# The gate's check ahead of its last products, Sigmoid for its exponential, and further expert jobs in the pairs' pipeline

**Profile.** One profiled execution on the slowest core, in us unless ns is written; L12 is line 12 of the kernel. 1 busy time (PEld: TensorE's weight loads), 2 busy tenths in 40 slices (PEclk: granted clock), 3 DMA queues, 4 the chain that ended last, 5 costly groups with the idle time before them and its releaser, 6 DMA issues. The chain is left out here.

```text
span 1462.8 us, 39104 instructions
## 1 busy us (share of the span) xinstructions
PE 1310.2 (90%) x15512; PEld 693.5 (47%) x15512; DVE 1070.1 (73%) x510; ACT 1019.3 (70%) x1444; POOL 22.9 (2%) x20
## 2 busy tenths in 40 slices
PE   4999999999998899999999999499999986599996
PEld 3555555555554455555555554254464552344443
DVE  3999999999999899999999999523523674411101
ACT  2999999999999899999999999011202770132221
POOL 2000000000000000000000000001100000000000
PEclk8999999999999999999999999799999998699998
DMA  6444444444444444445444443040003001989960
GB/s 242 148 147 137 156 151 147 137 153 153 142 143 148 118 152 147 136 154 153 141 144 150 151 140 115 2 166 29 30 0 113 4 2 63 346 333 396 396 253 16
DMA packets 101234, 214.06 MB, mean 146 GB/s; under 512 B 9646, under 2 KB 10158, under 8 KB 101180
## 3 DMA queue, kind: packets, MB, share of 16 engines
q1 hardware_dynamic: 101180, 213.32, 43.8%
HBM read 212.76 MB, written 0.52 MB: 146 GB/s over the span
## 5 line engine op out<-in xcount | busy, mean ns | idle before, releaser
L452 DVE TENSOR_TENSOR rk<-rk,probs 128x4096 f32<-128x4096 f32 x196 | 867.4, 4426 | 22.1 <-ACT probs L339 15.1
L339 ACT ACTIVATE probs<-sc_three,bias 128x1536 f32<-128x1536 f32 x392 | 606.6, 1547 | 0.0
L524 PE MATMUL sc_one<-qt,kt 32*128 32x256 f32 x1572 | 446.9, 403 | 51.2 <-ACT probs L337 47.1
L524 PE MATMUL sc_three<-qt,kt 32*128 32x256 f32 x4716 | 452.4, 403 | 0.0
L554 PE MATMUL acc<-probs,nat 128*32 128x256 f32 x6272 | 421.5, 386 | 7.9 <-DVE raw L469 6.3
L524 PEld LDWEIGHTS sc_one<-qt,kt 32*128 32x128 f32 x1572 | 262.8, 185 | 236.7 <-ACT probs L337 215.2
L524 PEld LDWEIGHTS sc_three<-qt,kt 32*128 32x128 f32 x4716 | 278.5, 185 | 0.0
L337 ACT ACTIVATE probs<-sc_one,bias 128x512 f32<-128x512 f32 x392 | 271.8, 693 | 8.9 <-PE sc_three L524 8.7
L554 PEld LDWEIGHTS acc<-probs,nat 128*32 128x32 f32 x6272 | 164.2, 109 | 206.8 <-issue 130.7
L805 ACT ACTIVATE rk<-b_bank,brk_c 128x512 f32<-128x512 f32 x16 | 11.0, 685 | 111.7 <-PE b_bank L1047 111.7
L348 ACT ACTIVATE x_junk<-msk 128x256 f32<-128x256 int32 x198 | 84.3, 426 | 0.0
(11 more groups left out here) (249 smaller groups left out, 886.4 us busy)
## 6 DMA issues: line engine op xcount, KB each, us to landing
kt<-in_ctx_k SPq DMA_DIRECT2D x196, 256.0 KB, 2.7
nat<-in_ctx_v SPq DMA_DIRECT2D x196, 256.0 KB, 3.0
w<-in_w SPq DMA_DIRECT2D x16, 2048.0 KB, 17.9
msk<-in_mask_c SPq DMA_DIRECT2D x66, 384.0 KB, 3.0
rk<-in_w SPq DMA_DIRECT2D x8, 2048.0 KB, 15.9
wr<-in_w SPq DMA_DIRECT2D x4, 2048.0 KB, 12.5
past<-in_w SPq DMA_DIRECT2D x4, 2048.0 KB, 16.6
past<-in_past_t SPq DMA_DIRECT2D x1, 2048.0 KB, 17.3
```

Source lines behind the costliest of these rows:

```text
L339: act.activation(probs[:, u % SLOTS, 1:HG], three[:, u % 2], ACT.Exp, bias=bias[:, 1, at]).then_inc(S["exp"], 1)
L452: dve.tensor_tensor(into, into, probs[:, u % SLOTS:u % SLOTS + 2], ALU.add).then_inc(S["den"], 1)
L524: return pe.matmul(out, keys[rows], qt[rows, of], start=True, stop=True, tile_position=(HD * j, 0))
```

**Old kernel.**

- time, median of 3 runs: 1466.82 us (1465.28 to 1470.36)
- the profiled execution's own time: 1464.73 us
- its span in the profile: 1462.8 us
- TensorE (PE) matmul busy: 1310.2 us, 90%
- VectorE (DVE) busy: 1070.1 us, 73%
- ScalarE (ACT) busy: 1019.3 us, 70%
- mean granted TensorE clock: 0.97 of full speed

**Reference program.**

```python
# end of the recursive attention
gate = sigmoid(concat([output, recursive_output], -1) @ Wg + bg)
output = output * (1.0 - gate) + recursive_output * gate
# experts: x is the normalised residual
probs = softmax(x @ gate_w.T)
top2_p, top2_i = top_k(probs, 2)
w = top2_p / max(top2_p.sum(-1), 1e-10)
all_out = gelu(x @ w1[e] + b1[e]) @ w2[e] + b2[e]      # for every expert e
moe = w[:, 0] * all_out[top2_i[:, 0]] + w[:, 1] * all_out[top2_i[:, 1]]
x = residual + clip(x + moe, -100, 100)
```

**Change tried.**

- The gate is computed by ScalarE's Sigmoid instead of Exp, and VectorE's add of one and reciprocal are gone.
- The one product of the check (`few` with `ones`) is issued ahead of the second half of the gate's products.
- The router's weights `gw` and the biases `b1` are kept from the start and loaded during self-attention.
- The bias products into `down` and one of the counting products stand behind the first expert product of pair 0.
- A further job's tokens are picked, gathered and turned back during the job (or the last pair) before it; the scatter of a job runs within the next one; the last scatter stands in the branch that ends the list. The first of the jobs is prepared even where none is wanted.

```diff
             sp.wait_ge(S["pmm"], 16)
             sp.dma_start(past[:, :, half:], pastv[1][:, :, half:]).then_inc(S["past_hi"], 16)
+            sp.dma_start(gw[:], a["gate_t"].rearrange("(t p) e -> p t e", p=P)).then_inc(gate_in, 16)
+            sp.dma_start(b1[:], a["b1_c"]).then_inc(gate_in, 16)
...
                 act.wait_ge(S["gmm"], m + 1)
-                act.activation(gate[m], z_ps[:, m], ACT.Exp, scale=-1.0).then_inc(S["ez"], 1)
+                act.activation(gate[m], z_ps[:, m], ACT.Sigmoid).then_inc(S["ez"], 1)
...
                 dve.wait_ge(S["ez"], m + 1)
-                link(dve.tensor_scalar(gate[m], gate[m], 1.0, None, ALU.add))
-                link(dve.reciprocal(gate[m], gate[m]))
                 link(dve.tensor_tensor(diff[:, m], diff[:, m], gate[m], ALU.mult))
...
             gate_inputs().then_inc(S["rT"], 1)
-            gate_products(range(CT, 2 * CT))
             pe.wait_ge(S["okrow"], 5)
             pe.matmul(bank[0:1, 6, 0:1], few[:, 3:4], ones[:, 0:1], start=True, stop=True).then_inc(S["oksum"], 1)
+            gate_products(range(CT, 2 * CT))
             pe.wait_ge(S["flag"], 1)
...
         def _(sp):
-            sp.dma_start(gw[:], a["gate_t"].rearrange("(t p) e -> p t e", p=P)).then_inc(S["gate_in"], 16)
-            sp.dma_start(b1[:], a["b1_c"]).then_inc(S["b_in"], 16)
             sp.dma_start(b2[:], a["b2"]).then_inc(S["b_in"], 16)
...
                 with act.If(wanted(act, n)):
                     job = PAIRS + n
                     e = expert_of(act, n)
-                    own_tokens(job, job % 2)
                     raw_half(job)
+                    if n + 1 < MORE:
+                        own_tokens(job + 1, (job + 1) % 2)
                     gelu(job, [(slice(0, P), bass.ds(e, 1))])
...
+            pick_further(0)
+            raw_half(PAIRS - 1)
+            back(PAIRS)
 
             def further(n):
                 if n == MORE:
+                    dve.wait_ge(S["scattered"], PAIRS + n)
                     return
                 with dve.If(wanted(dve, n)):
                     job = PAIRS + n
...
+                    if n + 1 < MORE:
+                        pick_further(n + 1)
                     raw_half(job)
-                    dve.wait_ge(S["scattered"], job + 1)
+                    if n + 1 < MORE:
+                        back(job + 1)
                     further(n + 1)
                 with dve.Else():
-                    dve.nop()
+                    dve.wait_ge(S["scattered"], PAIRS + n)
 
             further(0)
-            dve.wait_ge(S["scattered"], PAIRS)
...
+            def ahead(job):
+
+                done = PICKS * min(job + 1, PAIRS) + 2 * QT * max(0, job + 1 - PAIRS)
+                half = PICKS // 2 if job + 1 < PAIRS else QT
+                gather(job + 1, (job + 1) % 2, done + half)
+                pe.wait_ge(S["from"], job + 1)
+                back(job + 1, (job + 1) % 2, done + 2 * half)
+
             gather(0, 0, PICKS // 2)
             back(0, 0, PICKS)
-            pe.wait_ge(S["b_in"], 32)
-            pe.wait_ge(S["shE"], 1)
-            for m in range(QT):
-                pe.matmul(down[:, m], share_t[:, m * P:(m + 1) * P], b2[:], start=True, stop=True,
-                          skip_group_check=True)
-            pe.wait_ge(S["over"], 1)
-            pe.matmul(small[0:VE, C_COUNT + 1:C_COUNT + 2], before[0:VE, 0:VE], over[:, 0:1], start=True, stop=True)\
-              .then_inc(S["counted"], 1)
-
             for i in range(PAIRS):
                 pe.wait_ge(w1_in[i % 2], 32 * (i // 2 + 1))
                 first_product(i, halves_of(i, w1))
                 if i == 0:
+                    pe.wait_ge(S["over"], 1)
+                    pe.matmul(small[0:VE, C_COUNT + 1:C_COUNT + 2], before[0:VE, 0:VE], over[:, 0:1], start=True,
+                              stop=True).then_inc(S["counted"], 1)
+                    pe.wait_ge(S["b_in"], 16)
+                    pe.wait_ge(S["shE"], 1)
+                    for m in range(QT):
+                        pe.matmul(down[:, m], share_t[:, m * P:(m + 1) * P], b2[:], start=True, stop=True,
+                                  skip_group_check=True)
                     pe.wait_ge(S["over"], 3)
...
-                if i + 1 < PAIRS:
-                    gather(i + 1, (i + 1) % 2, PICKS * (i + 1) + PICKS // 2)
-                    pe.wait_ge(S["from"], i + 1)
-                    back(i + 1, (i + 1) % 2, PICKS * (i + 2))
+                ahead(i)
                 turn(i, 0)
...
-            scatter(PAIRS - 1)
 
             def further(n):
                 if n == MORE:
+                    scatter(PAIRS + n - 1)
                     return
                 with pe.If(wanted(pe, n)):
                     job = PAIRS + n
                     every = slice(0, P)
-                    picks = PICKS * PAIRS + 2 * QT * n
-                    gather(job, job % 2, picks + QT)
-                    back(job, job % 2, picks + 2 * QT)
-                    pe.wait_ge(S["from"], job + 1)
                     pe.wait_ge(x_in[n % 2], 32 * (n // 2 + 1))
                     first_product(job, [(every, w1[2 + n % 2])])
+                    if n + 1 < MORE:
+                        ahead(job)
                     turn(job, 0)
+                    scatter(job - 1)
+                    if n + 1 < MORE:
+                        pe.wait_ge(S["from"], job + 2)
                     turn(job, 1)
                     second_product(job, [(every, w2[2 + n % 2])])
-                    scatter(job)
                     further(n + 1)
                 with pe.Else():
-                    pe.nop()
+                    scatter(PAIRS + n - 1)
```

More of the change, by code:

```diff
@@ L91, in build @@
         rk = keep.sb("rk", [P, CT, NP * SP_])
+        gw = keep.sb("gw", [P, CT, NE])
+        b1 = keep.sb("b1", [P, NE, FT])
         past_ready = sem("past_ready")
+        gate_in = sem("gate_in")
         w1_in = [sem(f"w1_in{b}") for b in range(2)]
@@ L97, in build @@
         with ExitStack() as mem:
-            self_attention(nc, Buffers(nc, mem), sem, a, ident, ones, xres, wr, past, rk, past_ready, w1_in, w2_in)
+            self_attention(nc, Buffers(nc, mem), sem, a, ident, ones, xres, wr, past, rk, past_ready, w1_in, w2_in, gw, b1, gate_in)
         with ExitStack() as mem:
-            experts(nc, Buffers(nc, mem), sem, a, ident, ones, xres, out, wr, past, rk, w1_in, w2_in)
+            experts(nc, Buffers(nc, mem), sem, a, ident, ones, xres, out, wr, past, rk, w1_in, w2_in, gw, b1, gate_in)
 class Buffers:
@@ L650, in _, with self_attention @@
             last.then_inc(S["proj"], 1)
-def self_attention(nc, mem, sem, a, ident, ones, xres, wr, past, rk, past_ready, w1_in, w2_in):
+def self_attention(nc, mem, sem, a, ident, ones, xres, wr, past, rk, past_ready, w1_in, w2_in, gw, b1, gate_in):
     KT = NP * SP_ // P
@@ L1231, in _, with experts @@
             pe.nop().then_inc(S["left"], 1)
-def experts(nc, mem, sem, a, ident, ones, xres, out, wr, past, rk, w1_in, w2_in):
+def experts(nc, mem, sem, a, ident, ones, xres, out, wr, past, rk, w1_in, w2_in, gw, b1, gate_in):
     HALF = P // 2
@@ L1245, in experts @@
     ht = mem.sb("c_ht", [P, CT, SQ])
-    gw = mem.sb("gw", [P, CT, NE])
-    b1 = mem.sb("b1", [P, NE, FT])
     b2 = mem.sb("b2", [NE, D])
@@ L1287, in experts @@
     S = {n: sem("c_" + n) for n in (
-        "gate_in", "b_in", "iota", "dv", "hT", "hE", "logit", "nmax", "p", "share", "chosen", "counted", "over",
+        "b_in", "iota", "dv", "hT", "hE", "logit", "nmax", "p", "share", "chosen", "counted", "over",
         "extra", "sel", "gathered", "backed", "mine", "from", "y_out", "scattered", "shT", "shE",
@@ L1353, in _ @@
                                accum_out=one[:, m, 1:2]).then_inc(S["p"], 1)
-            act.wait_ge(S["b_in"], 32)
+            act.wait_ge(gate_in, 32)
             def own_tokens(n, b):
@@ L1379, in _ @@
                 raw_half(i)
-                if i + 1 < PAIRS:
-                    own_tokens(i + 1, (i + 1) % 2)
+                own_tokens(i + 1, (i + 1) % 2)
                 gelu(i, [(slice(x * HALF, (x + 1) * HALF), slice(2 * i + x, 2 * i + x + 1)) for x in range(2)])
@@ L1495, in _, with pick_further @@
             list_further()
[L1496 to L1499, removed]
+            for i in range(PAIRS - 1):
+                wait(dve, S["backed"], i)
+                pick_tokens(i + 1)
                 raw_half(i)
-                if i + 1 < PAIRS:
-                    back(i + 1)
+                back(i + 1)
+            def pick_further(n):
+                job = PAIRS + n
+                e = expert_of(dve, n)
+                v = dve.value_load(extra[0:1, MORE + n:MORE + n + 1], min_val=0, max_val=VE - 1)
+                dve.wait_ge(S["backed"], job - 1)
+                at = place_v[:].rearrange("p m n e -> p m (n e)")
+                every = slice(0, P)
+                select(job, job % 2, [(every, at, bass.ds(v, 1))])
```

(10 more changed lines are left out.)

**Estimate beforehand.** Two chains in which TensorE waits for others, the gate's end and the serial further jobs, set the end; 6.1 us (6.3 plus 0.4 less 0.6) and 9.3 us together save 15.4: 1451.5 us, range 1446 to 1457.5.

**Effect.** The kernel now needs 1.4% less time.

The changed kernel takes 1445.59 us (1443.63 to 1446.70, four runs) against 1467.60 us (1465.28 to 1470.36): ratio 0.9858, 95% interval 0.9840 to 0.9875, or 18.3 to 23.5 us less. The profiled execution took 1446.70 us, its span is 1444.9 us (1464.73 and 1462.8 before).

What follows compares the result with a forecast made beforehand.

Steps and rivals of the forecast that it cites:

- the end of the gate: Gate's end: VectorE done near 1234, SyncE's expert loads, issued to 1240.68, become the new end; 6.3 us saved.
- the pipelined further jobs: After the last pair: pipelining cuts 52.6 us to 43.2, each job taking 18.7 us; 9.3 us saved.
- TensorE's branch at the gate: Gate's end: TensorE still branches after its products, and only then does SyncE issue the expert loads, to 1240.68.
- The table load: Gate: Sigmoid was expected to need a table load, hidden under the products; no time charged.
- 0.5 us for its branch: Further jobs: each pipelined job was estimated to take 0.5 us for its branch beside its 18.7 us.
- The loads: Pairs and further jobs: loads at 387 GB/s, nearly saturated, move with TensorE's progress that triggers them; nothing charged.
- The bias products: forecast to cost 0.6 us: Pair 0: bias products moved behind the first expert product cost about 0.6 us, by estimate.
- The router's weights: 0.4 us forecast: Router, after the gate: its weight loads waited for the gate weights; keeping these adds some 0.4 us of saving.
- The feared slowdown: First 1195 us: kept buffers move addresses and code; a 2% loss, 24 us, would give 1475 us; chance of slower 0.02.

**Why the prediction was right in direction and too small in size.**

**The main cause.** The forecast was 15.4 us less, 1451.5 us, with a range of 1446 to 1457.5; the kernel went from 1467.6 to 1445.6 us, 22.0 less (18.3 to 23.5), which is 0.4 us below the range. The traces place it: from the last transposes of self-attention to the output sums it takes 214.76 us instead of 233.44, 18.68 less. Two gains carry it, the end of the gate (11.48 us) and the pipelined further jobs (10.75 us); a loss around pair 0 of the experts (3.55 us) stands against them. By the prediction's terms the gate gave 5.1 us more than forecast and the jobs 1.4 more, and the products around pair 0 cost 3.35 more; that the sum came as near as it did is in part luck, as these misses offset each other. Undoing both parts of the gate lengthened the gate's stretch by 11.64 us and the kernel to 1458.25 us; making the jobs serial again lengthened their stretch by 10.37 us and the kernel to 1454.61 us.

**The step that failed: TensorE's branch at the gate.** The prediction said that VectorE would be done early, and that SyncE's load issues would become the end of the stage; both held (VectorE 1234.4, SyncE 1236.45 on the trace, the next stage 0.4 us later). It then took SyncE's issues from the trace of before unmoved, since "TensorE still branches after its products", and so saw a gain of 6.3 us. In fact the branch runs while the products that TensorE has queued are still being worked off: SyncE, which waits for the last product and for the branch, was released 0.04 us after the last product, instead of 4.8 us after TensorE's last instruction. The gain was 11.48: of the 5.1 us more, 4.55 are the earlier release, and 0.5 are SyncE's two large issues, which took 3.75 us instead of 4.24. With the check put back behind the products and nothing else changed, the release moved from 8.25 to 13.28 us after the transposes, and the stage began 5.22 us later. The Trainium skill, "Advanced Engine Details and Errata", section "Engine Queue Depths", gives TensorE a queue of 64 on this chip; the trace agrees so far as the 8 products here (16 records, with 16 weight loads) did not hold up the branch.

**Sigmoid and the check are worth more together than apart.** Exp with its add and reciprocal put back cost the stage 4.45 us, the check put back 5.22, both 11.64. Two chains end the stage, and the later one counts. From the transposes on, SyncE ends at 12.41 us in the changed kernel and VectorE at 10.37. Exp again moves VectorE to 16.77, 6.4 later, of which the first 2.0 pass under SyncE's chain. The check again moves SyncE to 17.62 and VectorE to 16.19. With both, VectorE ends at 23.96, and SyncE's 17.51 no longer counts. The vector work taken out is 7.6 us (two adds of 0.43 and two reciprocals of 3.35 us on the timeline of before); 4.45 of it counted with the check ahead, and 6.4 with it behind.

**The table load was forecast and stayed hidden.** Sigmoid needs one: 1.28 us at 1228.63, done at 1229.91, while the products ran until 1232.25. The Trainium skill, "ScalarE: Activation LUTs", section "What ACT_TABLE_LOAD costs", states 1283 ns for the load and a further 1380 ns for a drain. The load agrees; of the drain no row shows anything here: the first Sigmoid starts at 1229.92, and in pair 0 the load of GELU's table begins 0.01 us behind a copy and the first GELU 0.02 us behind the load.

**The further jobs: right mechanism, 9.3 forecast, 10.75 measured.** The forecast was that a pipelined job takes as long as a steady pair, 18.7 us, and 0.5 us for its branch. No branch showed (1.0 us less for the two jobs): each job's first product follows the product ahead of it without a gap, so TensorE had passed the branch while products were still running, as at the gate. The jobs themselves took 18.53 us and, to the end of the second one's products, 18.34 (0.5 us less). The loads, which run at 389 GB/s during the pairs, were rightly left out: pairs 1 to 5 took 93.38 us in both kernels.

**The bias products: forecast to cost 0.6 us; by the traces they cost 3.1, and 1.2 to 3.1 over five kernels with one profile each.** With them put back ahead of the first expert product, and all else as changed, the stretch from the transposes to the sums was 3.09 us shorter. Their own time merely changes place: the first product starts 1.8 us sooner and pair 0 has 2.0 us more work. The rest is TensorE's clock: granted at 1.00 during the first product, it fell to the lower level, 1.2 GHz, ahead of pair 1's gather, which then took 3.61 us instead of 2.06. In all five kernels with the bias products behind (the changed one and four with other parts undone), the gather took 3.3 to 3.8 us; in all three with them ahead (the kernel before, the same with the kept buffers, and this one), 2.1. The gate at its old length did not change that (3.69 us). The order does not explain the other 1.3 us, in pair 0's second product (10.09 against 8.79 us): that product took 7.09 to 8.78 us in the other four kernels with the same order. From the start of the expert stage to the end of pair 0 the five took 1.2 to 3.1 us more than the kernel with the products put back. Why this order of the same work brings the fall ahead of the gather is open: TensorE was idle 0.98 us right ahead of the gather in the kernel before and in the changed one, and in the one with the products put back, too.

**The router's weights: 0.4 us forecast, none kept.** The weights were to be ready sooner and save 0.4 us. In the kernel before with only the kept buffers and early loads, the router's products began 0.37 us sooner, and the first expert product 0.01; the time was the same (ratio 1.0007, 0.9997 to 1.0016).

**What remains.** The medians differ by 22.0 us, the traces behind the transposes by 18.7; that lies within the interval of the measurement (18.3 to 23.5), and the rest was not traced to a cause. The profiled execution of before, 1464.73 us, is shorter than its four timed runs, and that of the changed kernel, 1446.70 us, is the longest of its four, so the two profiles show less than the medians. Ahead of the transposes the code does the same work in all eight kernels, but for two small loads; there their single profiles lie between 1222.30 and 1225.74 us, without order. A spread of that size, 3.4 us, can also hide the 3.09 us that the trace shows for the bias products: the timed runs with and without them put back (1446.04 and 1445.59 us) neither show nor exclude that gain. The feared slowdown of that first part by moved buffers did not come.

**What to carry to other kernels.**

A branch that depends on a computed flag cost each engine some 3 to 5 us here; issue what computes the flag ahead of work that doesn't need it, and the branch can be hidden on the engine that has the work queued as well as on those that wait, as it was here. When two chains end a stage nearly together, cut both, and price each by what the other leaves. And look at the granted clock after moving small products between large ones: work that only changes its place can change the rate of what follows.

**What the runs showed of the hardware that was not expected.**

- TensorE passes a flag's read and branch while queued products run: it was through by 0.04 us after the last product, when SyncE was released. Where the flag came behind the products, SyncE's release followed the flag by 4.5 to 5.0 us (4.51 in the kernel before, 5.00 with the check put back). VectorE shows 3.5 to 3.9 us from the flag to its first instruction behind the branch (3.65 in the changed kernel, 3.85 with both parts of the gate undone), and ScalarE 3.1 to 3.2 us to the table load for Sigmoid (3.18 in the changed kernel).
- TensorE's clock can fall between two products of one stage: granted at 1.00 over 1259.1 to 1269.1 (the first product, 1.9 us of bias products, six small ones and most of 0.98 us of idling), mean 0.56 over the next 3.9 us, with a gather of 3.61 us instead of 2.06. It was back at 1.00 by the gather's end, and fell again ahead of the second product.
